# An adjacency layer with eight experts: loads reordered, groups drained singly, biases as one product per group

**Trace summary.** The page is one execution under the profiler, slowest core; times in us unless marked ns, Lnnn a source line. Parts: engine busy times, 40 slices in busy tenths (PEclk is TensorE's granted clock), DMA queues, the critical chain, the costliest instruction groups (busy, mean ns, idle before and its releaser), DMA issues.

```text
span 121.8 us, 2540 instructions; the slowest of 8 cores (120.1 to 121.8 us)
## 1 busy us (share of the span) xinstructions
PE 110.9 (91%) x778; PEld 101.0 (83%) x778; DVE 88.2 (72%) x167; ACT 59.1 (49%) x103; POOL 46.0 (38%) x93
## 2 busy tenths in 40 slices
PE   3991999999999999999999979973999999999990
PEld 1331999999999999999999979973999888888880
DVE  1429359697947697899999999698216387885572
ACT  4039349999959999657599734200120700200000
POOL 4263164648648468868681003618102000000000
PEclk9999599999999999999999999997559999999999
DMA  2999999889999959760050320000000000001201
GB/s 72 228 219 230 225 392 403 261 239 296 205 279 409 349 170 295 197 219 0 0 170 11 78 94 5 0 0 0 0 0 0 8 0 0 3 0 43 86 0 43
DMA packets 6925, 15.92 MB, mean 131 GB/s; under 512 B 1144, under 2 KB 1656, under 8 KB 6912
## 3 DMA queue, kind: packets, MB, share of 16 engines
q1 hardware_dynamic: 6912, 15.76, 42.8%
HBM read 15.23 MB, written 0.52 MB: 129 GB/s over the span
## 4 chain that ended last, share of the span: by engine, by line
PE 72%; DVE 9%; issue 5%; DMA 5%; ACT 4%; POOL 1%; SPq 1%; DVEq 0%; ACTq 0%; POOLq 0%
PE bank L816 17%; PE bank L762 12%; PE bank L764 11%; PE bank L763 11%; PE bank L767 7%; PE bank L766 7%; DMA adj_in<-adj_shared 5%; PE bank L813 3%; DVE adj_lo L518 2%; ACT x_in L418 2%; ACT w_hi L445 2%; DVE x L682 2%; DVE w_lo L553 1%; PE bank L794 1%; DVE xn_lo L505 1%
## 5 line engine op out<-in xcount | busy, mean ns | idle before, releaser
L762 PE MATMUL bank<-xn_hi,adj_hi 128*128 128x258 f32 x128 | 38.3, 299 | 4.9 <-DVE xn_lo L505 2.7
L764 PE MATMUL bank<-xn_hi,adj_lo 128*128 128x258 f32 x128 | 37.5, 293 | 0.0
L763 PE MATMUL bank<-xn_lo,adj_hi 128*128 128x256 f32 x128 | 37.3, 291 | 0.0
L762 PEld LDWEIGHTS bank<-xn_hi,adj_hi 128*128 128x128 f32 x128 | 25.7, 201 | 5.9 <-issue 5.9
L766 PE MATMUL bank<-xn_hi,mask 128*128 128x258 f32 x96 | 27.5, 286 | 0.0
L767 PE MATMUL bank<-xn_lo,mask 128*128 128x256 f32 x96 | 27.4, 286 | 0.0
L764 PEld LDWEIGHTS bank<-xn_hi,adj_lo 128*128 128x128 f32 x128 | 25.6, 200 | 0.0
L763 PEld LDWEIGHTS bank<-xn_lo,adj_hi 128*128 128x128 f32 x128 | 25.6, 200 | 0.0
L418 ACT ACTIVATE x_in<-x_in,shift,rstd 128x256 f32<-128x256 f32 x32 | 18.1, 615 | 4.7 <-POOL shift L357 4.7
L767 PEld LDWEIGHTS bank<-xn_lo,mask 128*128 128x128 f32 x96 | 18.6, 193 | 0.0
L766 PEld LDWEIGHTS bank<-xn_hi,mask 128*128 128x128 f32 x96 | 18.5, 193 | 0.0
(11 more groups left out here) (85 smaller groups left out, 142.1 us busy)
## 6 DMA issues: line engine op xcount, KB each, us to landing
adj_in<-adj_shared SPq DMA_DIRECT2D x16, 384.0 KB, 8.2
x_in<-x_all SPq DMA_DIRECT2D x16, 256.0 KB, 9.6
adj_tile<-adj_joined SPq DMA_DIRECT2D x4, 512.0 KB, 10.9
x_in<-w_exp SPq DMA_DIRECT2D x4, 512.0 KB, 5.0
x<-x_own SPq DMA_DIRECT2D x1, 512.0 KB, 9.1
out<-x SPq DMA_DIRECT2D x4, 128.0 KB, 1.9
work<-b_exp SPq DMA_DIRECT2D x2, 8.0 KB
gate_raw<-gate SPq DMA_DIRECT2D x1, 9.0 KB, 7.3
```

The costliest lines, as they stand in the source:

```text
L762: nc.tensor.matmul(agg[g][:, 0:DX], a_hi, x_hi, start=start, stop=False)
L763: nc.tensor.matmul(agg[g][:, 0:D], a_hi, x_lo, start=False, stop=False)
L764: mm = nc.tensor.matmul(agg[g][:, 0:DX], a_lo, x_hi, start=False, stop=stop)
```

**Old kernel.**

- time, median of 3 runs: 123.17 us (122.03 to 123.71)
- the profiled execution's own time: 123.31 us
- its span on the slowest core: 121.8 us (120.1 to 121.8 over the cores)
- TensorE busy: 110.9 us (91%)
- VectorE busy: 88.2 us (72%)
- ScalarE, GpSimd busy: 59.1 us, 46.0 us
- DMA: 15.92 MB, mean 131 GB/s
- chain that ended last: TensorE 72%, VectorE 9%, issue 5%, DMA 5%, ScalarE 4%

**Task.**

```python
# x: (4096, 256), adj: (4096, 4096), float32; 8 experts
def layernorm(x):
    m = mean(x); v = var(x)
    return (x - m) / sqrt(v + 1e-5)

def gnn(cur, inc_m):
    mask = inc_m > 0
    head = mask / max(sqrt(sum(mask * mask, -1)), 1e-12)
    inc = inc_m + head
    return (inc @ cur) / sum(inc, -1)

def ffn(x, W_gate, b_gate, W_thr, b_thr, W_exp, b_exp):
    adapted = softmax(x @ W_gate + b_gate) - sigmoid(x @ W_thr + b_thr) * 0.25
    weights = where(adapted >= 0, adapted, 0)
    weights = weights / where(sum(weights) == 0, 1, sum(weights))
    ex_out = einsum('td,edf->etf', x, W_exp) + b_exp[:, None, :]
    return einsum('etf,te->tf', ex_out, weights)

x = x + gnn(layernorm(x), adj)
x = x + ffn(layernorm(x), ...)
```

**Modification.**

- Loads: chunk by chunk, x then its adjacency; weight quarters go through one buffer of their own at chunks 2, 6, 10 and 13, adjacency tiles at 3 to 6. The ring for x has 6 places instead of 8. ScalarE makes the adjacency's high part after x of the same chunk; VectorE makes the adjacency's low part after the next statistics and x's low part. Weights are split among the chunks.
- The warm-up has 36 products instead of 24.
- Each of the three shared groups gets its own reciprocal root, degree and scale; ScalarE copies the counts.
- The bias product at the head of each expert sum and the picked rows are gone. The normalised weights are written three times into a wider tile, turned by TensorE, split, and multiplied once per group with the biases; VectorE adds the result. The PSUM ring has 5 banks instead of 6.

```diff
-X_RING = 8
+X_RING = 6
...
-TILE_LOAD_AT = (1, 3, 5, 7)
-OTHERS_LOAD_AT = 6
-OWN_LOAD_AT = 10
-W_LOAD_AT = (13, 15)
-SIGNS_AT = (2, 4, 6, 7)
+TILE_LOAD_AT = (3, 4, 5, 6)
+W_LOAD_AT = (2, 6, 10, 13)
+OTHERS_LOAD_AT = 7
+OWN_LOAD_AT = 12
+SIGNS_AT = (3, 5, 6, 7)
+W_HIGH_AT = (3, 7, 11, 14)
+W_LOW_AT = (3, 7, 11, 14)
...
-WARM_UP = 24
+WARM_UP = 36
 TURN_AT = (24, 28)
+BIAS_AFTER = (2, 2, 2, 0)
...
-        FFN_BANKS = (2, 4, 5, 0, 1, 3)
+        weight_out = [bank[6][:, k * P:(k + 1) * P] for k in range(G)]
+        bias_out = [bank[k][:, at:at + D] for k, at in ((3, 0), (3, D), (7, 0), (7, D))]
+        FFN_BANKS = (2, 4, 5, 0, 1)
...
             def load_w(q):
-                sp.wait_ge(xn_lo_ready, CHUNKS - X_RING + 2 * q + 2)
-                sp.dma_start(w_place(q), w_quarter(w_exp, q)).then_inc(w_landed[q], 16)
-
-            load_x(0)
+                if q > 0:
+                    sp.wait_ge(w_lo_ready, q)
+                sp.dma_start(w_in[:, :], w_quarter(w_exp, q)).then_inc(w_landed[q], 16)
+
             for k in range(CHUNKS):
-                if k + 1 < CHUNKS:
-                    load_x(k + 1)
+                load_x(k)
                 load_adj(k)
+                if k in W_LOAD_AT:
+                    load_w(W_LOAD_AT.index(k))
                 if k in TILE_LOAD_AT:
                     load_tile(TILE_LOAD_AT.index(k))
...
-            pick_rows()
-            pool.wait_ge(bounded, SHARED)
-            inverse_norms(groups_of(0)).then_inc(inverse_ready, 1)
+            for g in BATCHES[0]:
+                pool.wait_ge(bounded, g + 1)
+                inverse_norm(g).then_inc(inverse_ready, 1)
...
+            def count_of(g):
+
+                act.wait_ge(bounded, SHARED)
+                nc.scalar.activation(count[:, g:g + 1], agg_m[g][:, D:D + 1], ACT.Copy).then_inc(counted, 1)
...
-            high(0)
             for k in range(CHUNKS):
                 normalise_x(k)
-                if k + 1 < CHUNKS:
-                    high(k + 1)
+                high(k)
+                if k in W_HIGH_AT:
+                    w_high(W_HIGH_AT.index(k))
...
+            def degree_of(g):
                 dve.wait_ge(counted, SHARED)
+                dve.wait_ge(inverse_ready, g + 1)
+                nc.vector.scalar_tensor_tensor(degree[:, g:g + 1], count[:, g:g + 1], inv_norm[:, g:g + 1],
+                                               agg[g][:, D:D + 1], ALU.mult, ALU.add).then_inc(degree_ready, 1)
...
+                    copies = weight_n[:, g, 0:32 * len(PART_ROWS)].rearrange("p (c i) -> p c i", i=32)[:, :, 0:E]
+                    nc.vector.tensor_scalar(copies, weight[:, g, :].unsqueeze(1).to_broadcast([P, len(PART_ROWS), E]),
+                                            wsum[:, 2, g:g + 1], None, ALU.mult).then_inc(weights_ready, 1)
+
+            def weight_low(b):
...
+            def add_bias(g):
+
+                dve.wait_ge(bias_out_ready, SHARED if g < SHARED else G)
+                dve.wait_ge(combined, combined_by(EXPERTS.index((g, BIAS_AFTER[g]))))
+                nc.vector.tensor_tensor(x1[:, g, :], bias_out[g], x1[:, g, :], ALU.add).then_inc(bias_added, 1)
...
                 masks(k)
-                low(k)
                 if k + 2 < CHUNKS:
                     statistics_x(k + 2)
                 low_x(k)
+                low(k)
+                if k in W_LOW_AT:
+                    w_low(W_LOW_AT.index(k))
...
-            w_low(0)
-            w_low(1)
             low(CHUNKS)
-            w_low(2)
             low(CHUNKS + 1)
             bound_counts()
-            counts()
-            w_low(3)
+            degree_of(0)
+            inverse_degree(0)
+            scale_of_masked(0)
+            add_first(0)
+            degree_of(1)
+            add_masked(0)
+            inverse_degree(1)
+            statistics(0)
+            scale_of_masked(1)
+            variance(0)
             low(CHUNKS + 2)
-            degrees()
-            inverse_degrees()
-            add_first(0)
             add_first(1)
-            add_masked(0)
+            degree_of(2)
+            add_masked(1)
+            inverse_degree(2)
+            statistics(1)
+            scale_of_masked(2)
+            variance(1)
+            normalise(0)
+            low(CHUNKS + 3)
             add_first(2)
...
             for n in range(6, len(EXPERTS)):
                 combine(n)
+                if n == 8:
+                    for g in BATCHES[0]:
+                        add_bias(g)
+                if n == 9:
+                    weight_low(1)
+                if n == EXPERTS.index((JOINED, BIAS_AFTER[JOINED])):
+                    add_bias(JOINED)
...
+            def turn_weights(b):
+                pe.wait_ge(weights_ready, groups_of(b).stop)
...
+                for g in BATCHES[b]:
+                    nc.tensor.transpose(weight_out[g], weight_n[:, g, :], ident[:, :]).then_inc(weight_turned_once, 1)
+
+            def biases(b):
+                pe.wait_ge(weight_lo_ready, b + 1)
...
+                for g in BATCHES[b]:
+                    nc.tensor.matmul(bias_out[g], weight_turned[:, g, :], b_parts[:, :], start=True, stop=True
+                                     ).then_inc(bias_out_ready, 1)
...
             def multiply(o, g, at):
-                q, first = divmod(at.start, PAIR * D)
-                nc.tensor.matmul(o, b_rows[:, q, :], b_parts[:, first:first + at.stop - at.start], start=True, stop=False)
...
+                if n == 5:
+                    turn_weights(0)
+                if n == 8:
+                    biases(0)
+                if n == 9:
+                    turn_weights(1)
+                if n == 11:
+                    biases(1)
```

More of the change, by code:

```diff
@@ L35 @@
 W_QUARTERS = 4
-B_LOW = 32
-B_ROWS = B_LOW + PAIRS
+PART_ROWS = (0, 32, 64)
 ROW_PAIR = 2
@@ L87 @@
 SPREAD_AT = 9
-SCALE_MASK_AT = (11, 11, 13, 14)
-JOIN_AT = (12, 12, 14, 15)
+SCALE_MASK_AT = (11, 11, 12, 13)
+JOIN_AT = (12, 12, 13, 14)
 GATE_HIGH_AT = 8
@@ L105, in build_program @@
     w_exp = nc.dram_tensor("w_exp", [P, DH, E * D], F32, kind="ExternalInput").ap()
-    b_exp = nc.dram_tensor("b_exp", [PAIRS, PAIR * D], F32, kind="ExternalInput").ap()
+    b_exp = nc.dram_tensor("b_exp", [E, D], F32, kind="ExternalInput").ap()
     gate = nc.dram_tensor("gate", [P, DH, NG], F32, kind="ExternalInput").ap()
@@ L118, in build_program @@
         x_in = sb("x_in", [P, X_RING, CHUNK * D])
+        w_in = sb("w_in", [P, TILE])
         adj_in = sb("adj_in", [P, ADJ_RING, WIDTH])
@@ L136, in build_program @@
         work = sb("work", [P, SHARED, D])
[L137 to L140, removed]
+        b_in = work[:, 0, :]
+        b_parts = sb("b_parts", [P, D], F32R)
         stats0 = sb("stats0", [P, J, STAT])
@@ L176, in build_program @@
         wsum = sb("wsum", [P, 3, G])
-        weight_n = sb("weight_n", [P, G, E])
+        weight_n = sb("weight_n", [P, G, P])
+        weight_turned = xn_lo[:, 0:G * P // D, :].rearrange("p j d -> p (j d)").rearrange("p (g i) -> p g i", i=P)
         bank = [ctx.enter_context(nc.psum_tensor(f"bank{k}", [P, 512], F32)) for k in range(8)]
@@ L222, in build_program @@
         b_zeroed = sem("b_zeroed")
-        rows_step = sem("rows_step")
-        b_rows_ready = sem("b_rows_ready")
+        weights_zeroed = sem("weights_zeroed")
+        weight_turned_once = sem("weight_turned_once")
+        weight_hi_ready = sem("weight_hi_ready")
+        weight_lo_ready = sem("weight_lo_ready")
+        bias_out_ready = sem("bias_out_ready")
+        bias_added = sem("bias_added")
         b_hi_ready = sem("b_hi_ready")
@@ L277, in combined_by @@
             return PAIR * (n + 1)
-        def w_place(q):
-            return x_in[:, 2 * q:2 * q + 2, :].rearrange("p k e -> p (k e)")
         def w_quarter(t, q):
@@ L305, in load_w @@
             def load_w(q):
-                sp.wait_ge(xn_lo_ready, CHUNKS - X_RING + 2 * q + 2)
-                sp.dma_start(w_place(q), w_quarter(w_exp, q)).then_inc(w_landed[q], 16)
-            load_x(0)
+                if q > 0:
+                    sp.wait_ge(w_lo_ready, q)
+                sp.dma_start(w_in[:, :], w_quarter(w_exp, q)).then_inc(w_landed[q], 16)
             for k in range(CHUNKS):
-                if k + 1 < CHUNKS:
-                    load_x(k + 1)
+                load_x(k)
                 load_adj(k)
+                if k in W_LOAD_AT:
+                    load_w(W_LOAD_AT.index(k))
                 if k in TILE_LOAD_AT:
                     load_tile(TILE_LOAD_AT.index(k))
-                if k in W_LOAD_AT:
-                    load_w(W_LOAD_AT.index(k))
                 if k == OTHERS_LOAD_AT:
                     sp.wait_ge(b_zeroed, 1)
-                    for row in (0, B_LOW):
-                        sp.dma_start(b_in[row:row + PAIRS, :], b_exp).then_inc(b_landed, 16)
+                    for row in PART_ROWS:
+                        sp.dma_start(b_in[row:row + E, :], b_exp).then_inc(b_landed, 16)
                     sp.wait_ge(gate_zeroed, 1)
```

(147 more changed lines are left out.)

**Forecast.** TensorE was taken to set the end almost throughout, losing time through VectorE's order of work, with VectorE limiting the experts. Sum: 123.2 - 5 (drain) - 0.5 (experts) + 1 (start), about 118.8 us, range 116.2 to 122.2.

**Effect.** The edit cost 10.7% of the run time.

| | before | changed |
|---|---|---|
| time, median | 123.36 us (122.03 to 123.71, 4 runs) | 136.12 us (135.51 to 136.34, 4 runs) |
| ratio to before | | 1.107, interval 1.089 to 1.125 |
| span of the cores in the profile | 120.1 to 121.8 us | 127.2 to 134.7 us |
| VectorE waiting for x, slowest core (all cores) | 6.1 us (3.1 to 7.5) | 28.6 us (20.9 to 28.7) |

Slower by a tenth, where I had forecast faster by 4%.

What follows compares the result with a forecast made beforehand.

Steps and rivals of the forecast that it cites:

- a loss of 1 us there, all told: At the start: longer warm-up bridges the idle, but the fourth chunk's x comes behind a weight quarter; net loss 1 us.
- The rival that I named: Early chunks: reordered loads starve several, dropping the clock, and weight parts delay joined tiles; 6 us lost, 124 us; slower 0.08.
- The rival's other half: Joined tiles: weight parts among the chunks delay them; part of the 6 us lost, no chance of its own.
- The drain: After the chunks: earlier weight splits and group-by-group draining save about 2.2 us idle and 2.7 us by full clock, about 5 us.
- The experts: Experts' phase: 17 bias products go, 3.9 us of TensorE, but VectorE limits and gains some 2.5 us; worth perhaps 0.5 us.
- The longer warm-up: At the start: should bridge the idle before 11.65; the clock of 0.57 in the next 3.94 us costs 1.7 us.

**Why the prediction was wrong.**

**The main cause.** The forecast was 118.8 us; the kernel took 136.1. The reordered loads bring x late, and VectorE, which works in order, takes the statistics of a chunk ahead of the low parts of earlier ones. It waited 28.6 us for x (6.1 before), TensorE 15.6 us for VectorE's low parts (2.2 before), and the chunks took 78.6 us instead of 61.0. Putting x one chunk ahead of the adjacency in the queue, with a seventh place for it, brought the ratio to the old kernel from 1.107 to 1.011, and VectorE's first step after the chunks from 91.34 to 78.99 us. With two landing places for the weights and 1.8 MB fewer weight bytes as well, the ratio was 0.971.

**The step that failed.** The sum had one term for the start and the reordered loads: "a loss of 1 us there, all told". It was 18.5 us (0.99 at the start, 17.53 in the chunks). I had read one late x from the trace, the fourth chunk's, and took it for a cost paid once. I did not follow the queue's own waits. In the changed kernel x of chunk j is issued behind the adjacency of chunk j-1, which waits for VectorE's low part of chunk j-5; VectorE takes the statistics of chunk j before the low part of chunk j-2. Two chunks of VectorE work then cover a landing whose median was 6.8 us and which took up to 11.46 us on the path; two such chunks take some 6 us (an estimate from the statistics of three chunks in a row, which began at 42.64, 45.18 and 48.85 us). Right behind a weight quarter the cover is shorter still. The eighth chunk's x went out at 29.94 us, once a weight split that ended at 28.97 had let the second quarter into the queue; VectorE was ready for it at 31.96 us and waited 7.36. Each late x delays the low parts and splits that release the next loads. Before, x went one chunk further ahead and the adjacency's low part came before the statistics; after the fourth chunk's 1.99 us only one more wait for x came, of 1.71 us.

**Three things make x late, and they overlap.** Each removed alone helped: x ahead (ratio 1.011), no wait for the weights' buffer (1.043), few weight bytes (1.038). The shares cannot be added, since all shorten the same wait: x ahead and two landing places for the weights together took 123.84 us (a single run), within the 123.83 to 125.14 us of x ahead alone. Taking most of the weight bytes out of that kernel as well brought it to 118.7 to 119.8 us, so the bytes were what was left. How they act is less certain: in a profiled execution of the kernel with the bytes, of 126.68 us, x went into the queue at 21.26 us, behind a weight quarter and a tile of 512 KB each, and took 16.4 us to land.
The Trainium skill, page "DMA: Bandwidth & Descriptors", section "Queues, rings and completion order", says that each DMA engine consumes a ring's descriptors in order; the 16.4 us agree with that, though no run here tests it by a second queue.

**The rival that I named was right in kind.** That "the reordered loads starve several early chunks, dropping the clock again" is what happened. It was priced at 6 us, 124 us in all; the starving went on to the last chunks, where VectorE still waited 2.7 us for x. The clock was the smaller part: TensorE ran 6.3 us at a granted clock of 0.51 after 6.2 us of idling, which costs some 3.1 us (6.3 times 0.49), where the old kernel had lost 1.7 us that way at the start of its chunks. The rival's other half, weight parts that delay the joined tiles, did not show: TensorE was busy for 12.44 of their 12.66 us.

**VectorE's order by itself was not the cause.** With the adjacency's low part put back ahead of the statistics the ratio was 1.112; x's own low part still stood behind them, and TensorE waited 13.6 us for that instead. The queue's wait for adjacency places fell from 20.3 to 9.1 us, but its wait for the weight splits rose from 15.5 to 25.6. That the short cover behind the weight quarters, which this order leaves as it was, held the time up is likely from this but was not tested by itself.

**What held.** The drain: the joined tiles with the drain went from 18.0 to 12.7 us at full clock, 5.4 us against 5 forecast (of these, 2.7 for the clock; 6.00 us at 0.50 would make 3.0). The degree came 1.1 us after TensorE had ended the chunks (92.32 after 91.20), where it had come 5.6 us after (78.31 after 72.68). The experts: TensorE's busy time fell by 2.2 us, VectorE's rose by 2.2, and the stage gained 0.3 us against 0.5. That VectorE would limit there is borne out: the chain that ended last stays on VectorE from 111.18 to 124.90 us. The longer warm-up kept the full clock through the first chunk, as expected (1.00 from 12.64 to 15.00 us, where it had been 0.57). These gains reach the total only once x is on time: with x ahead, two landing places and few weight bytes, the drain takes 12.3 us and the kernel is 2.9% faster than the old one.

**What stays open.** The fastest of these kernels brings only an eighth of the weight bytes, so its output is not the layer's. Whether all weights can be placed so that x stays on time was not tried. Nor was moving the tiles back by themselves; they were loaded at chunks 3 to 6 instead of 1 to 7, and are part of the same backlog.

**What to carry to other kernels.**

When loads on one queue wait for places that an engine frees, and that engine waits in order for those loads, count the lead: how many of the engine's steps lie between what releases a load's issue and what needs it. Compare that with the landing time under load. Moving one load by one position, or putting a transfer that waits, or a large one, ahead of it, can turn a hidden latency into a loop that pays it again at every turn; the queue's own waits in the profile show it, the busy shares alone don't.

**What the runs showed that I had not expected.**

- Loads of one size land after very different times: 256 KB of x took between 3.3 and 16.4 us in one execution, the longest right behind 1 MB of other loads in the queue.
- The starved kernel is uneven: its cores took 127.2 to 134.7 us in one execution, against 120.1 to 121.8 us before, and which core is slowest changes from run to run.
- Three columns' reciprocal roots in one GpSimd instruction showed 3.03 us in the old kernel, the first of three single ones 0.56 us on the changed kernel's chain. GpSimd spans are rough, but the degree did come 0.98 us after the bounds in place of 3.58 us (92.32 - 91.34 against 78.31 - 74.73).
